# Casting weights in the transfer: all int32 weights of a gated block through GpSimd's DMA queue

## The edit

All weight pieces are issued by GpSimd, whose DMA queue converts int32 to fp16 on the way, straight into the 16 ring slots. A piece from the 17th on waits until TensorE is done with its slot. The staging slots and all casts on ScalarE and VectorE are gone; the context has its own staging buffer and its own quantized buffer. VectorE does the scaling and the adding of a finished down block. x, the context, the row of down scales and the outputs stay on SyncE's queue.

```diff
-        stage = sb("stage", [P, STAGE, 2 * H], I32)
         w16 = sb("w16", [P, RING, 2 * H], F16)
+        ctx_stage = sb("ctx_stage", [P, KT, H], F32)
+        ctx_slots = ctx_stage[:, :, :].rearrange("p (s a) n -> p s (a n)", a=2)
+        q_ctx = sb("q_ctx", [P, KT, H], F16)
...
         def sync_program(sp):
             sp.dma_start(x_row[:, :], x).then_inc(x_in, 16)
             for s in range(CTX_SLOTS):
-                sp.dma_start(stage[:, s, :].bitcast(F32), ctx_in[:, s, :]).then_inc(ctx_arrived[s], 16)
+                sp.dma_start(ctx_slots[:, s, :], ctx_in[:, s, :]).then_inc(ctx_arrived[s], 16)
             sp.dma_start(down_row[:, :], down_s).then_inc(down_row_in, 16)
-            for p in range(PIECES):
-                slot, before = (p + CTX_SLOTS) % STAGE, p - STAGE
-                if before >= 0:
-                    sp.wait_ge(act_cast, before + 1)
-                    sp.wait_ge(dve_cast, before + 1)
-                elif slot < CTX_SLOTS:
-                    sp.wait_ge(q_ready, 2 * slot + 2)
-                sp.dma_start(stage[:, slot, 0:piece_words(p)], piece_source(p)).then_inc(piece_in[p], 16)
...
         def gpsimd_program(pool):
+            def load(p):
+                if p >= RING:
+                    pool.wait_ge(piece_used, p - RING + 1)
+                pool.dma_start(w16[:, p % RING, 0:piece_words(p)], piece_source(p)).then_inc(piece_in[p], 16)
...
+            for p in range(RING):
+                load(p)
             pool.wait_ge(down_row_in, 16)
             nc.gpsimd.partition_broadcast(down_scale[:, :], down_row[:, :], P).then_inc(scale_spread, 1)
             pool.wait_ge(maxes_ready, 2)
             nc.gpsimd.partition_all_reduce(max_out[:, :], max_in, P, RMAX).then_inc(scale_max, 1)
-            for b, (first, width, _) in enumerate(DOWN_BLOCKS[:-1]):
-                cols = slice(first, first + width)
-                pool.wait_ge(block_scaled, b + 1)
-                nc.gpsimd.tensor_tensor(x1[:, cols], scaled[:, 0:width], x1[:, cols], ALU.add).then_inc(out_ready, 1)
+            for p in range(RING, PIECES):
+                load(p)
...
         # TensorE, gate/up and down
-                    pe.wait_ge(cast, f + 1)
+                    pe.wait_ge(piece_in[f], 16)
...
-                pe.wait_ge(dve_cast, p + 1)
+                pe.wait_ge(piece_in[p], 16)
-                    if t == tiles // 2:
-                        pe.wait_ge(act_cast, p + 1)
...
         # ScalarE; VectorE's loop over p becomes sum_parts(g), hidden(g), hidden_low(g) for g in range(GROUPS)
-            for p in range(2, PIECES):
-                cast(p)
-                g = group_after(p, 0)
-                ...
+            for g in range(GROUPS):
+                act.wait_ge(gate_summed, g + 1)
+                ...
...
         # VectorE, scale_block
+                dve.wait_ge(block_scaled, b + 1)
+                V.tensor_tensor(x1[:, cols], scaled[:, 0:width], x1[:, cols], ALU.add).then_inc(out_ready, 1)
```

More of the change, by code:

```diff
@@ L31 @@
 PSUM_SLOTS = 3
-STAGE = 9
 RING = 16
-LAG = 2
 DOWN_BLOCKS = ((0, 512, 4), (512, 384, 4), (896, 128, 14))
@@ L96, in flamingo_block @@
         turned_a = ps16[:, A_BANK, :].rearrange("p (k m) -> p k m", k=KT)
-        stage = sb("stage", [P, STAGE, 2 * H], I32)
         w16 = sb("w16", [P, RING, 2 * H], F16)
-        ctx_stage = stage[:, 0:CTX_SLOTS, :].rearrange("p s n -> p (s n)").bitcast(F32).rearrange(
-            "p (k n) -> p k n", k=KT)
-        q_ctx = w16[:, RING - CTX_SLOTS:, :].rearrange("p s n -> p (s n)").rearrange("p (k n) -> p k n", k=KT)
+        ctx_stage = sb("ctx_stage", [P, KT, H], F32)
+        ctx_slots = ctx_stage[:, :, :].rearrange("p (s a) n -> p s (a n)", a=2)
+        q_ctx = sb("q_ctx", [P, KT, H], F16)
         x_row = sb("x_row", [P, X_ROW], F32)
@@ L179, in flamingo_block @@
         xT_lo = sem("xT_lo")
-        act_cast = sem("act_cast")
-        dve_cast = sem("dve_cast")
         piece_used = sem("piece_used")
@@ L192, in flamingo_block @@
         last_out_ready = sem("last_out_ready")
-        def group_after(p, steps):
-            g, rest = divmod(p - (GROUP - 1) - LAG - steps, GROUP)
-            return g if rest == 0 and 0 <= g < GROUPS else None
         def sync_program(sp):
@@ L278, in tensor_program @@
                 weights = w16[:, f % RING, :].rearrange("p (a k m) -> p a k m", a=2, k=KT)
-                for a, cast, freed in ((0, act_cast, gate_summed), (1, dve_cast, up_summed)):
+                for a, freed in ((0, gate_summed), (1, up_summed)):
                     if j == 0 and g >= PSUM_SLOTS:
                         pe.wait_ge(freed, g - PSUM_SLOTS + 1)
-                    pe.wait_ge(cast, f + 1)
+                    pe.wait_ge(piece_in[f], 16)
                     for k in range(KT):
@@ L322, in ctx_affine_tile @@
                 affine(ctx_stage[:, k, :], ctx_stage[:, k, :], R2, Z2).then_inc(ctx_affine, 1)
[L324 to L336, removed]
             act.wait_ge(x_in, 16)
@@ L363, in scalar_program @@
             nc.scalar.activation(x1[:, :], x1[:, :], ACT.Identity, bias=rows[:, 1:2]).then_inc(x_ready, 1)
-            cast(0)
-            cast(1)
             nc.scalar.activation(rows[:, 0:1], rows[:, 1:2], ACT.Silu)
@@ L378, in scalar_program @@
             nc.scalar.copy(x1T[:, :], ps[:, A_BANK, 0:P]).then_inc(x1T_ready, 1)
-            for p in range(2, PIECES):
-                cast(p)
-                g = group_after(p, 0)
[L383 to L395, removed]
+            for g in range(GROUPS):
+                act.wait_ge(gate_summed, g + 1)
+                if g:
+                    act.wait_ge(h_ready, g)
+                for j in range(GROUP):
+                    f = g * GROUP + j
+                    ins = nc.scalar.activation(silu[:, j, :], gate[:, j, :], ACT.Silu, scale=gs_eff[:, f:f + 1])
+                ins.then_inc(silu_ready, 1)
+                act.wait_ge(h_ready, g + 1)
+                nc.scalar.copy(hid[:, g * GROUP:(g + 1) * GROUP, 0, :], hfull[:, :, :]).then_inc(hid_hi, 1)
         def vector_program(dve):
@@ L450, in ctx_to_integers @@
                 to_integers(ctx_stage[:, k, :], q_ctx[:, k, :], clipped, q_ready)
[L452 to L464, removed]
             def sum_parts(g):
@@ L502, in scale_block @@
                 first, width, _ = DOWN_BLOCKS[b]
+                cols = slice(first, first + width)
                 dve.wait_ge(piece_used, block_end[b] + 1)
@@ L505, in scale_block @@
                     dve.wait_ge(out_ready, b)
-                V.tensor_tensor(scaled[:, 0:width], ps[:, DOWN_BANK[b], 0:width], down_scale[:, first:first + width],
+                V.tensor_tensor(scaled[:, 0:width], ps[:, DOWN_BANK[b], 0:width], down_scale[:, cols],
                                 ALU.mult).then_inc(block_scaled, 1)
+                dve.wait_ge(block_scaled, b + 1)
+                V.tensor_tensor(x1[:, cols], scaled[:, 0:width], x1[:, cols], ALU.add).then_inc(out_ready, 1)
             def finish_turned():
@@ L599, in vector_program @@
             link(V.tensor_scalar(down_scale[:, :], down_scale[:, :], DSC, None, ALU.mult))
[L601 to L609, removed]
+            for g in range(GROUPS):
+                sum_parts(g)
+                hidden(g)
+                hidden_low(g)
+            for b in range(len(DOWN_BLOCKS) - 1):
+                scale_block(b)
             finish_turned()
```

## What the kernel has to compute

```python
def fake_quant(x, scale, zp):
    q = jnp.clip(jnp.round(x / scale + zp), 0.0, 255.0)
    return (q - zp) * scale

# step 1; x is (2, 512, 1024), ctx_4096 is (2, 1024, 1024), all float32
x = x + tanh(g_xattn) * matmul(fake_quant(layernorm(x), s1, z1), fake_quant(ctx_4096, s2, z2))
# step 2; gate_t, up_t (3584, 1024) and down_t (1024, 3584) are int32 in -1..1
y = layernorm(x)
gate = y @ (gate_t * gate_s[:, None]).T
up = y @ (up_t * up_s[:, None]).T
x = x + tanh(g_ffn) * ((silu(gate) * up) @ (down_t * down_s[:, None]).T)
```

## The kernel as it stood

| what | value |
| --- | --- |
| median of 3 runs | 156.94 us (156.61 to 157.38) |
| profiled execution, its own time | 156.33 us |
| span of its slowest core (core 7) | 155.0 us |
| spans of the 8 cores | 152.3 to 155.0 us |
| TensorE matmul busy | 97.6 us (63%) |
| VectorE busy | 90.0 us (58%) |
| ScalarE busy | 80.0 us (52%) |
| GpSimd busy | 5.0 us (3%) |
| moved by DMA | 49.44 MB, mean 319 GB/s |

### Profiler output for the unedited kernel

How to read it: one execution, slowest core, us unless ns; L and a number is a source line. 1 busy time by engine, 2 the same in 40 slices (tenths; PEclk the granted TensorE clock), 3 DMA queues, 4 the chain that set the end, 5 groups by cost and what they waited for, 6 DMA issues and landing times.

```text
span 155.0 us, 2002 instructions; the slowest of 8 cores (152.3 to 155.0 us)
## 1 busy us (share of the span) xinstructions
PE 97.6 (63%) x673; PEld 64.2 (41%) x673; DVE 90.0 (58%) x207; ACT 80.0 (52%) x117; POOL 5.0 (3%) x12
## 2 busy tenths in 40 slices
PE   0000599027999997498467646664595647667784
PEld 0000333025688885376355435543442212233253
DVE  0387899988689957266465384453854232152353
ACT  3049997338077856355564374443654243244552
POOL 2000020000000000000000000000000000030020
PEclk9999999965599999959999999999779999999999
DMA  3999999999999999999999999999999999999982
GB/s 107 234 302 332 318 353 347 326 323 351 332 321 349 334 336 328 342 353 340 328 349 347 321 342 342 338 334 306 334 332 340 347 354 324 317 346 321 330 293 83
DMA packets 8651, 49.44 MB, mean 319 GB/s; under 512 B 961, under 2 KB 1601, under 8 KB 3650
## 3 DMA queue, kind: packets, MB, share of 16 engines
q1 hardware_dynamic: 8642, 49.32, 95.3%
HBM read 48.80 MB, written 0.52 MB: 318 GB/s over the span
## 4 chain that ended last, share of the span: by engine, by line
DMA 72%; PE 13%; ACT 7%; DVE 5%; issue 2%; SPq 0%; DVEq 0%; ACTq 0%
DMA stage<-in_down 36%; DMA stage<-in_gate_up 30%; PE ps L256 6%; DMA stage<-in_ctx 6%; PE ps L285 4%; ACT w L335 2%; ACT stage L318 2%; PE ps L266 1%; PE ps L310 1%; DVE x_row L565 1%; DVE stats L417 1%; ACT a_q L350 1%; ACT xq L345 1%; ACT aT L355 1%; PE ps L245 1%
## 5 line engine op out<-in xcount | busy, mean ns | idle before, releaser
L335 ACT CAST w<-stage 128x1024 f16<-128x1024 int32 (+5 forms) x52 | 45.6, 881 | 46.8 <-DMA stage<-in_gate_up 22.7
L285 PE MATMUL ps<-xT,w 128*128 128x256 f16 x448 | 57.1, 290 | 20.0 <-ACT w L335 19.0
L463 DVE CAST w<-stage 128x1024 f16<-128x1024 int32 (+5 forms) x52 | 31.5, 607 | 50.6 <-DMA stage<-in_gate_up 25.6
L285 PEld LDWEIGHTS ps<-xT,w 128*128 128x128 f16 x448 | 45.2, 104 | 31.7 <-ACT w L335 13.3
L310 PE MATMUL ps<-w,hid 128*128 128x512 f16 (+1 forms) x112 | 24.4, 360 | 10.8 <-DVE w L463 10.5
L310 PEld LDWEIGHTS ps<-w,hid 128*128 128x128 f16 x112 | 10.0, 100 | 25.0 <-DVE w L463 17.0
L390 ACT ACTIVATE silu<-gate,gs_eff 128x128 f32<-128x128 f32 x28 | 9.8, 396 | 7.6 <-DVE gate L476 7.5
L318 ACT ACTIVATE stage<-stage,x_row,der 128x1024 f32<-128x1024 f32 x8 | 9.5, 1235 | 3.2 <-DMA stage<-in_ctx 3.2
L245 PE MATMUL ps<-ident,a_q 128*128 128x128 f16 x8 | 1.0, 305 | 15.9 <-ACT a_q L350 15.9
L476 DVE TENSOR_REDUCE gate<-ps 128x256 f32<-128x512 f32 x14 | 9.6, 685 | 1.4 <-PE ps L285 1.4
L476 DVE TENSOR_REDUCE up<-ps 128x256 f32<-128x512 f32 x14 | 9.6, 684 | 0.9 <-PE ps L285 0.6
(11 more groups left out here) (69 smaller groups left out, 41.9 us busy)
## 6 DMA issues: line engine op xcount, KB each, us to landing
stage<-in_gate_up SPq DMA_DIRECT2D x28, 1024.0 KB, 24.0
stage<-in_down SPq DMA_DIRECT2D x7, 1024.0 KB, 27.9
stage<-in_ctx SPq DMA_DIRECT2D x4, 1024.0 KB, 13.3
stage<-in_down SPq DMA_DIRECT2D x5, 768.0 KB, 25.1
stage<-in_down SPq DMA_DIRECT2D x4, 384.0 KB, 18.2
stage<-in_down SPq DMA_DIRECT2D x5, 256.0 KB, 7.8
x_row<-in_x SPq DMA_DIRECT2D x1, 543.5 KB, 5.8
stage<-in_down SPq DMA_DIRECT2D x2, 192.0 KB, 9.8
```

The costliest lines, as they stand in the source:

```text
L285: mm = pe.matmul(ps[:, bank + a, j * 2 * P:(j + 1) * 2 * P], weights[:, a, k, :], xT[:, k, :, :].rearrange("p m c -> p (m c)"), start=(k = ...
L335: nc.scalar.copy(w16[:, p % RING, mine], stage[:, (p + CTX_SLOTS) % STAGE, mine]).then_inc(act_cast, 1)
L463: V.tensor_copy(w16[:, p % RING, mine], stage[:, (p + CTX_SLOTS) % STAGE, mine]).then_inc(dve_cast, 1)
```

## Expected

The prediction took the kernel to be bound by its transfers, not its engines, with the 49.4 MB unchanged. From 156.9 us it took 0.5 us off at the end and nothing else: 156.4 us, range 151 to 165 us.

## On the chip

The kernel now needs 0.89% more time.

The changed kernel takes 158.12 us (157.43 to 158.9, 6 runs) beside 156.7 us for the kernel before: a ratio of 1.0089, with a 95% interval of 1.0054 to 1.0124. It is slower by 0.9%, or 1.4 us, where 0.3% less was forecast. Its profiled execution took 157.8 us, with spans of 153.9 to 156.5 us.

What follows compares the result with a forecast made beforehand.

Steps and rivals of the forecast that it cites:

- The prediction's sum: Whole kernel: 156.9 - 0.5 = 156.4 us, with the last weights landing at about 151.2 us.
- off the path: GpSimd's issues and the adds moved to VectorE, taken to lie outside the chain of waits; no time counted.
- The small gain: At the end: the 0.3 us cast after the last weights and the last pieces' stages go, about 0.5 us off.
- The rate of the stream: Weight transfers: the same rate within a few per cent either way, because the memory side does the same work.
- The strongest rival: All weights: casting packets occupy DMA engines 5% longer, adding about 6.5 us, 163 us; slower by over 0.5% had chance 0.38.
- The contention at the start: Start: weights compete with x and context, in at about 32 us, not 18; first FFN matmul from 36.9 to 46 us.
- the lag: After the first FFN matmul: TensorE's 9 us delay, worked off after 9 of the 28 pieces, the stream never stopping.

Runs made afterwards that it cites:

- near copy of the changed kernel: The changed kernel with a small tensor_copy added on GpSimd after the all-reduce: 161.23 us beside 160.57 us for the kernel before, ratio 1.0091.
- the small add: The changed kernel with a small tensor_tensor add on GpSimd after the all-reduce: 157.61 us, ratio 1.0062 to the kernel before.

## Review

### Why the prediction was wrong

**The main cause: the first block's store went ahead of the last weights.** The forecast was 156.4 us, no change or slightly faster; measured were 158.12 us, 0.9% slower than before. All weight loads had left SyncE's queue, so its store of 256 KB, once queued behind them and issued at 145 to 147 us, went out at 133 us and moved from 137 to 141 us, while the last 14 weight pieces were still to come and the DMA engines had no idle time. With the stores held back until the weights were nearly in, and nothing else changed, the kernel took 159.5 us on a slower chip, where the kernel before took 160.57 us (ratio 0.993, 0.9897 to 0.9963) and a near copy of the changed kernel, with the early store, 161.23 us (ratio 1.0091). On the chip where the kernel before took 156.7 us, and with GpSimd's stop of 12.6 us at the start removed in both, holding the stores took the time from 157.61 to 156.33 us; the slowest execution with them held (156.79 us) was faster than the fastest without (157.15 us). The last 14 pieces took 15.8 to 16.1 us with the store in their way and 15.0 to 15.1 without; the kernel before took 14.7, and 15.8 when its store was put ahead of its last 8 pieces. So the store costs the stream 1.0 us in the two pairs of kernels profiled on one chip each, and 1.2 us in the pair from two chips, where its bytes at 330 GB/s would take 0.8 us.

**The step that failed.** The prediction's sum let the last weights land when they had before, at about 151 us; they landed 1.8 and 2.4 us later in the two profiles of the changed kernel. It put GpSimd's issues and the adds moved to VectorE "off the path", and asked what the loads' new queue does to the start and what the casts' going does to the end. It did not ask what becomes of the transfers that stay behind on the old one. Their order among the weights had been set by the queue, not by a wait, and the diff shows it only as a loop taken out ahead of the store. That two queues share engines without idle time was used for the start of the kernel and not for its end. Of the 1.8 and 2.4 us, the store explains about 1.0; some 0.3 us more belong to the last 14 pieces and the rest to the pieces before them, and of these two parts no run shows the cause.

**The small gain was right.** About 0.5 us was expected from the casts that fall away after the last weights. From the last weights to the end took 2.94 us before and 2.53 us after, 0.4 us less, and 2.5 to 2.6 us in every kernel without casts. With the stores held and the stop of GpSimd removed, 156.33 us is 0.4 us under 156.7 and close to the 156.4 us forecast for the kernel as it was, but part of that is luck: in the profiled execution the last weights of this kernel still landed 0.7 us later than before (151.6 beside 150.9 us), so the traces do not show the gain in time.

**The rate of the stream was right.** It was to be the same within a few per cent, since the memory side does the same work. Pieces 9 to 27 took 56.7 us before and 56.6 after. That the memory side is what sets this rate was argued from it, and no run isolates it.

**The strongest rival's premise was true, its consequence was not.** The prediction's way to a slower kernel was that a casting packet occupies a DMA engine longer, and that 5% more over all weights would add 6.5 us. A packet of 8 KB of source did take 398 ns where it took 388 (means over the cores, 50 to 110 us), and all queues together 5% more engine time, yet the stream of the large pieces lost nothing. Records of packets now overlap (1.04 of the engines' time from 50 to 130 us, 1.00 before), so a longer record need not keep the next packet waiting; what the added time is, no run shows. For small packets it may count. With the store out of the way the last 14 pieces still took 15.0 us and not 14.7, and a packet of 2 KB of source took 104 to 116 ns, by core, and not 96 to 105. That remainder of 0.3 us was not isolated by a run.

**The contention at the start was right in mechanism and absent in fact.** Weights beside x and the context were to hold the context back to 32 us and the first FFN matmul to 46 us. In the changed kernel that matmul started at 38.5 us, because GpSimd stood still for 12.6 us and let x and the context through alone. With that stop removed by one added instruction the context landed at 29.2 us and the matmul started at 46.2 us, and TensorE had made it up by 79 us. The prediction had the lag worked off after 9 pieces; TensorE first paused for weights after 18 to 20, and in the kernel before after 11 to 15: the sum took the added 9 us alone and left out the pieces that were waiting already when TensorE started. The stream did not stop for it, so neither start costs it anything that the traces show. In time the two differ by 0.5 us, within overlapping intervals (1.0111, 1.0077 to 1.0146, and 1.0062, 1.0041 to 1.0084); whether any of that is real stays open.

### What to carry to other kernels

When loads move from one queue to another, list the transfers that stay, and ask what had held each of them back: place in a queue is a wait that no line of code names (here 9 us, for the store of the first block). In a kernel that is bound by its transfers, a store whose result is not urgent should be made to wait for the last loads; here it then ran under the computation that follows them (issued at about 150 us and in at 152), and one wait was worth 1.3 us of 157.6. A longer packet need not be a slower stream: here packets took 3% longer (398 ns beside 388) and the large pieces landed at the same rate (pieces 9 to 27 in 56.6 us beside 56.7). Compare when pieces land, not how busy the engines are.

### What the runs showed of the hardware

GpSimd stood still for 9 to 14 us at a time with no busy instruction and no wait to show for it: in the changed kernel 12.6 us ahead of affine select and 9.4 ahead of the partition broadcast, and with the small add 10.8 ahead of that tensor_tensor. What it does in these stops is in no trace; that they are the load of a configuration was the author's assumption, and no run shows it. The stop at the very start goes with the instructions that come after it in the program: affine select started at 1.4 us in the kernel before, whose last work on GpSimd is a tensor_tensor, at 13.8 us in the changed kernel, where it is the all-reduce, at 14.9 us with a copy added, and at 1.4 us when a tensor_tensor was added. That fits something carried over from one execution to the next, which no run isolates. In the kernel before, a stop ahead of the partition broadcast can have been hidden under its wait of 17 us for the down scales; no run tells.

Transfers issued by GpSimd and by SyncE moved side by side. With x issued at 0.7 us and the weights from 2.1 us on, the 4.7 MB of x and context took until 29.2 us; they took until 19.5 us when the weights were issued from 15.1 us on (means of the cores). And the early store, issued at 133.4 us and in after 8.2 us, passed 12 pieces of weights that had been issued before it and took 20 to 45 us from issue to landing.

A cast from int32 to fp16 in the transfer ran at the rate of the plain loads before it, about 340 GB/s of source (170 GB/s as written) on the slowest core, with all 8 cores at work.
